# Depthwise stage, expert stage and masked convolution of a four-layer network: units turned later, filter taps dealt anew, statistics and mask steps placed elsewhere

## The chip, the core and the metric

The kernel runs on one core of a Trainium2 chip. The metric is the device time of one execution in microseconds (us), as a median of runs. The engines are TensorE (PE in the rows, PEld its weight load, PEq its sequencer), VectorE (DVE), ScalarE (ACT), GpSimd (POOL) and SyncE (SP); each works through its own queue in order and waits on semaphores.

## The reference

Four layers work on `x` of 4 images, 64 channels, 64 by 64 pixels. Each adds a convolution part and an expert part, each behind a normalisation over the channels (`_ln_c`, `_ln_t`). The change touches the end of this piece:

```python
x = x + _L1_conv_ref(_ln_c(x), L1_conv_w1, L1_conv_w3, L1_conv_w5, L1_conv_w_proj)
t = _to_tokens(x)
t = t + _L1_ffn_ref(_ln_t(t), ...)
x = _from_tokens(t, x)
x = x + _L2_conv_ref(_ln_c(x), L2_conv_weight, L2_conv_bias)
```

`_L1_conv_ref` puts the four pixels of each 2 by 2 square into 256 channels of a 32 by 32 picture, filters each channel by itself with one weight, with a 3 by 3 and with a 5 by 5 filter, and mixes the 768 results with `w_proj`. `_L1_ffn_ref` lets each of 32 experts choose 8 tokens of an image. `_L2_conv_ref` sets every 32 by 32 tile whose largest value is under 1e-6 to zero and makes a full 3 by 3 convolution.

## The kernel before

X lies as tokens on the 128 partitions. Every stage is a block with its own semaphores and a barrier of all engines behind it. Inside a block the order is that in which each engine's program is written.

`wavelet_conv`: 16 units of X are turned on TensorE (`w_product`) and evacuated by ScalarE into `half`; units 0 to 7 belong to images 0 and 1, units 8 to 15 to images 2 and 3. ScalarE also makes 14 diagonal matrices, one for each tap that TensorE takes. For each of four images there is a "low" and a "high" half of the channels. Low half: TensorE begins the five-wide filter with 5 taps (`begin_low`, into `w_conv`), VectorE adds the other 20 (`low`), TensorE makes the three-wide filter (`three_wide`, 18 matmuls, two records each), ScalarE reads it out (`conv_out`). High half: VectorE makes 5 taps of the five-wide filter (`head`) and the 9 of the three-wide (`three`); for the other 20 ScalarE makes a scaled copy (`w_scaled`, two buffers) and GpSimd adds it to `w_feats` (L990). When all five feature planes stand, TensorE mixes them (L1086, four products per image), and VectorE adds each product to X (`add_product`, during the next image's taps, and after the last tap for the last image).

`expert_choice` is called three times (e1, e2, e3). For e1 it makes the whole layer norm itself: sums on VectorE, means on ScalarE, centring on GpSimd (L114), squares on ScalarE, their sums on VectorE. For e2 the statistics come ready from `masked_conv`, and the stage begins with the scaling (`scaling`, L268). Afterwards TensorE makes the logits and VectorE takes the top 8 (L1505).

`masked_conv`: eight groups are centred and scaled. For each half (`h`) of the pairs VectorE finds the largest value per tile (`largest_of`, `largest_scaled`), TensorE turns it (`turn_largest`, L1823), VectorE reduces it (`take_by_tile`), TensorE turns again (`turn_by_tile`), VectorE makes the mask (`make_mask`), TensorE spreads it (`spread_mask`) and VectorE multiplies it into the scale (`apply_mask`). Units are turned, evacuated by ScalarE (`high`, L1770) and by VectorE (`low`, L1677), and 16 batches are convolved (`convolve`, L1850), turned back (`turn_back`, L1859), added to X (`halves`, L1685 and L1687) and prepared for e2's statistics (`centre`, `variance`). The weights are held as a rounded high part (ScalarE, L1797) and the low rest (VectorE, L1724).

## Time and profile before

| | us |
|---|---|
| three timed runs | 3532.89, 3548.12, 3547.93 |
| median of the runs | 3547.93 |
| profiled execution | 3528.54 |
| its span, first to last instruction | 3526.7 |

A row of a timeline gives the start, the duration, the engine, the line, the operation with its output and inputs, and the number of like instructions in a row; in brackets stands the idle time before it and what ended it. Times are from the start of the span.

### The profile page before, as it was taken

What the parts mean: (1) busy time and instruction counts of PE and PEld (TensorE: products, weight loads), DVE (VectorE), ACT (ScalarE), POOL (GpSimd) and SP (SyncE); (2) the same over time, 40 slices, a digit from 0 to 9 for tenths busy, and PEclk for the clock granted to TensorE, in tenths of its full rate; (3) what the DMA queues carried; (4) which work ended last, traced back from release to release, by engine and by line L of the source; (5) the groups of instructions that cost most, each with busy time, mean ns of one, the idle gap of its engine ahead of it and who ended that gap; (6) DMA issues with size and microseconds to landing.
All of it is one profiled execution on the core that took longest, in us unless ns stands there. A gap on an engine that the chain in (4) does not pass through costs nothing. (4 is left out here: it accounts for less than half of the span.)

```text
span 3526.7 us, 43940 instructions
## 1 busy us (share of the span) xinstructions
PE 2960.4 (84%) x16555; PEld 1929.7 (55%) x16555; DVE 2258.3 (64%) x3442; ACT 1209.1 (34%) x1770; POOL 1369.5 (39%) x1306
## 2 busy tenths in 40 slices
PE   6688888888888888886985585799999999999997
PEld 3377777777677777673654363244444444444445
DVE  4656666666666666666957776566666666666654
ACT  4011111111111111115534353555455455554445
POOL 1477777777777777765962201000000000000000
PEclk8888888888888878887997797699999999999999
DMA  4753333333333333320002011000000000000004
GB/s 125 162 136 105 105 104 105 105 104 105 104 104 105 105 104 104 105 87 10 0 1 63 0 36 25 1 1 1 1 1 1 1 1 1 1 1 1 1 1 105
DMA packets 147448, 196.07 MB, mean 56 GB/s; under 512 B 93540, under 2 KB 106822, under 8 KB 146823
## 3 DMA queue, kind: packets, MB, share of 16 engines
q0 software_dynamic: 55296, 151.07, 14.7%
q1 hardware_dynamic: 92039, 43.43, 5.2%
q8 instruction: 79, 1.29, 0.1%
q14 instruction: 34, 0.28, 0.0%
HBM read 172.90 MB, written 21.50 MB: 55 GB/s over the span
## 5 line engine op out<-in xcount | busy, mean ns | idle before, releaser
L668 POOL DMA_INDIRECT g_corners<-corner_table,g_index x1152 | 1094.5, 950 | 436.2 <-issue 350.6
L834 PE MATMUL g_turned<-ident,g_weighted 128*128 128x128 f32 (+1 forms) x5120 | 806.3, 330 | 153.1 <-DVE g_weighted L685 153.1
L834 PEld LDWEIGHTS g_turned<-ident,g_weighted 128*128 128x128 f32 (+1 forms) x5120 | 774.2, 233 | 220.6 <-DVE g_weighted L685 175.3
L2246 DVE TENSOR_REDUCE a_piece_max<-a_pieces 128x1 f32<-128x1024 f32 x492 | 602.1, 1224 | 359.1 <-PE a_pieces L2065 356.6
L2214 ACT ACTIVATE a_probs<-a_scores 128x1024 f32<-128x1024 f32 x512 | 503.3, 1020 | 581.0 <-PE a_scores L2141 580.4
L2097 PE MATMUL a_outs<-a_probs,a_value 128*64 128x512 f32 x2048 | 495.7, 605 | 0.0
L685 DVE TENSOR_TENSOR g_weighted<-g_corners,g_weight_now 128x2304 f32<-128x2304 f32 x128 | 327.0, 2554 | 259.0 <-DMA g_corners<-corner_table,g_index 249.6
L885 ACT ACTIVATE g_sample_t<-g_turned 128x512 f32<-128x512 f32 x128 | 76.4, 597 | 945.1 <-PE g_turned L834 945.1
L2051 POOL COPY a_value<-layer_normed 128x1008 f32<-128x1008 f32 x8 | 8.2, 1028 | 973.7 <-PE a_outs L2097 954.4
L2138 PE MATMUL a_scores<-a_query_hh,a_key 128*128 128x512 f32 x1024 | 318.0, 431 | 3.7 <-DVE a_query_hh L2257 1.9
L842 PE MATMUL g_product<-g_w_conv,g_sample_t 128*128 128x64 f32 (+1 forms) x1280 | 187.8, 284 | 107.7 <-ACT g_sample_t L887 107.7
L2097 PEld LDWEIGHTS a_outs<-a_probs,a_value 128*64 128x64 f32 x2048 | 124.3, 136 | 235.6 <-issue 228.8
L842 PEld LDWEIGHTS g_product<-g_w_conv,g_sample_t 128*128 128x128 f32 (+1 forms) x1280 | 161.6, 190 | 147.1 <-ACT g_sample_t L887 138.6
L2138 PEld LDWEIGHTS a_scores<-a_query_hh,a_key 128*128 128x128 f32 x1024 | 174.7, 190 | 89.1 <-issue 48.1
L2065 PE MATMUL a_pieces<-a_key,a_query_hh 64*128 64x512 f32 x984 | 222.3, 448 | 1.3 <-DVE a_piece_max L2246 1.3
L2065 PEld LDWEIGHTS a_pieces<-a_key,a_query_hh 64*128 64x128 f32 x984 | 92.4, 184 | 222.0 <-DVE a_piece_max L2246 212.5
L990 POOL TENSOR_TENSOR w_feats<-w_feats,w_scaled 128x1024 f32<-128x1024 f32 x80 | 188.8, 2361 | 26.7 <-ACT w_scaled L1022 21.0
L2141 PE MATMUL a_scores<-a_query_ll,a_key 64*128 64x512 f32 x1024 | 188.9, 447 | 0.0
L863 PE MATMUL m_expert_out<-m_experts,m_tok_t 65*128 65x512 f32 x256 | 153.1, 728 | 1.7 <-DVE m_scaled L756 1.7
L1283 POOL MEMSET e_inv_own<- 128x2 f32 x3 | 0.3, 99 | 358.8 <-POOLq L57 358.8
L2141 PEld LDWEIGHTS a_scores<-a_query_ll,a_key 64*128 64x128 f32 x1024 | 76.6, 186 | 94.2 <-issue 94.2
L759 DVE TENSOR_REDUCE m_mixed<-m_scaled 128x128 f32<-128x1024 f32 x64 | 122.7, 1918 | 2.2
(362 smaller groups left out, 3312.6 us busy)
## 6 DMA issues: line engine op xcount, KB each, us to landing
g_corners<-corner_table,g_index POOLq DMA_INDIRECT x1152, 2.7
corner_table<-deform_normed SPq DMA_DIRECT2D x256, 64.0 KB, 1.8
e_w<-in_L_ffn_weight_dram SPq DMA_DIRECT2D x3, 2080.0 KB
load_x<-in_x_dram SPq DMA_DIRECT2D x4, 1024.0 KB, 7.0
out_dram<-layer_normed SPq DMA_DIRECT2D x16, 256.0 KB, 2.1
e_sel<-in_sel_dram SPq DMA_DIRECT2D x3, 512.0 KB
w_proj<-in_proj_dram SPq DMA_DIRECT2D x1, 768.0 KB, 4.5
c_blocks<-in_conv_w_dram SPq DMA_DIRECT2D x1, 576.0 KB
```

Of the source, the lines that this page charges most:

```text
L668: pool.indirect_dma_start(corners[r][:, t].rearrange("p k c -> p (k c)"), None, rows[s], bass.IndirectOffsetOnAxis(ap=index_now[r][:, t:t ...
L685: dve.tensor_tensor(weighted[s % 2][:].rearrange("p n (k c) -> p k n c", c=C), corners[s][:], wt, ALU.mult) .then_inc(weighted_ready, 1)
L834: mm = pe.matmul(turned[0:part, h * P:(h + 1) * P], weighted[s % 2][:, n, at], k.ident[:], start=(n == 0), stop=(n == 3))
L842: mm = pe.matmul(product[:, 0:C], sample_t[0:part, h, :], w_conv[0:part, h, :], start=(h == 0), stop=(h == 4))
L863: mm = pe.matmul(expert_out[:, t, :], tok_t[:, (2 * a + t) * P:(2 * a + t + 1) * P], experts[:], start=True, stop=True)
L990: pool.tensor_tensor(acc, acc, scaled[:, tap % 2, :], ALU.add).then_inc(pool_done, 1)
L2065: mm = pe.matmul(out[:, e, :], query_hh[own_half(e), at:at + P], keys, start=True, stop=True)
L2097: mm = pe.matmul(outs[e * C:(e + 1) * C, :], value[:, 2 * u + e, :], probs[:, g % 4, e, :], start=(u == 0), stop=(u == STEPS - 1), skip_gr ...
L2138: pe.matmul(scores[:, r, e, :], key[n % 2][:, tiles[r][e]], query_hh[:, at], start=True, stop=False)
L2141: mm = pe.matmul(scores[:, r, e, :], key[n % 2][own_half(e), tiles[r][e]], query_ll[own_half(e), at], start=False, stop=True)
L2214: act.activation(probs[:, u % 4], scores[:, u % 2], ACT.Exp).then_inc(probs_ready, 1)
L2246: dve.tensor_reduce(piece_max[:, a, h:h + 1], banks.rearrange("p e q -> p (e q)"), AX_X, ALU.max, negate=True).then_inc(done, 1)
```

## The change

Three things are changed.

In `wavelet_conv` only units 0 to 7 are turned at the start. Units 8 and 9 are turned inside `begin_low(0)`, units 10 to 15 between the taps of `three_wide(0)`, and ScalarE evacuates them behind its first eight scaled taps. VectorE makes image 0's three-wide filter ahead of its low taps. In images 1 to 3 TensorE begins the five-wide filter with four taps, VectorE making 21; for image 3 the head has seven taps and GpSimd 18. Some ScalarE copies stand at other taps.

The statistics of e1's layer norm are made at the end of `wavelet_conv`: sums and means of 12 batches of 128x512 behind VectorE's last tap, centring of 15 on GpSimd behind its last add (into `normed`), squares on ScalarE, square sums on VectorE between the last adds; the rest follows the last add. e1 starts with the scaling, as e2 does.

In `masked_conv` the low rest of the weights goes from VectorE to GpSimd, and the mask's steps for the second half stand earlier on VectorE, and one on TensorE.

```diff
-        PE_TAPS = 5
-        HEAD_TAPS = 5
-        POOL_TAPS = K5 - HEAD_TAPS
+        PE_TAPS = (5, 4, 4, 4)
+        HEAD_TAPS = (5, 5, 5, 7)
+        POOL_TAPS = tuple(K5 - n for n in HEAD_TAPS)
...
+            for j in range(BATCHES - 1):
+                if j < AHEAD:
+                    pool.wait_ge(mean_ready, j + 1)
+                else:
+                    pool.wait_ge(own_mean_ready, j + 1 - AHEAD)
+                pool.tensor_tensor(batch_of(normed, j, C), batch_of(k.X, j, C), spread(mean[:, j]), ALU.subtract)\
+                    .then_inc(centred_ready, 1)
...
+            for u in range(BANDS):
+                half_out(u)
+            act.wait_ge(const_in, 32)
+            for n in range(K3 + max(PE_TAPS)):
+                by = weight(0, 3, n) if n < K3 else weight(0, 5, n - K3)
+                act.activation(diag[:, n, :], k.ident[:], ACT.Copy, scale=by).then_inc(diag_ready, 1)
 
             act.wait_ge(half_zero, 4)
-            act.wait_ge(half_ready, 2 * UNITS)
+            act.wait_ge(half_ready, 2 * BANDS)
...
+                if b == B // 2:
+                    act.wait_ge(half_ready, 2 * UNITS)
+                last = POOL_TAPS[b] - 1
+                for tap in range(POOL_TAPS[b]):
+                    at = through(POOL_TAPS, b) + tap
+                    if at >= 2:
+
+                        act.wait_ge(pool_done, at - 1)
+                    act.activation(square(scaled[:, at % 2, :]), window(b, 1, 5, HEAD_TAPS[b] + tap), ACT.Copy,
+                                   scale=weight(1, 5, HEAD_TAPS[b] + tap)).then_inc(scaled_ready, 1)
+                    if b == 0 and tap < BANDS:
+                        half_out(BANDS + tap)
-                    if tap in (14, 17):
-                        conv_out((tap - 14) // 3)
+                    if b < B - 1 and tap in (last - 5, last - 2):
+                        conv_out((tap - last + 5) // 3)
+                if b == B - 1:
+                    conv_out(0)
+                    conv_out(1)
...
+            def square_of(j):
+                if j < BATCHES - 1:
+                    act.wait_ge(centred_ready, j + 1)
+                else:
+                    act.wait_ge(last_centred, 1)
+                if j >= 2:
+                    act.wait_ge(square_sum_ready, j - 1)
+                act.activation(squares[:, j % 2], batch_of(normed, j, C), ACT.Square).then_inc(squares_ready, 1)
+
+            for j in range(AHEAD):
+                act.wait_ge(total_ready, j + 1)
+                act.activation(mean[:, j], total[:, j], ACT.Copy, scale=1.0 / C).then_inc(mean_ready, 1)
+            for j in range(BATCHES):
+                square_of(j)
...
+            def turn_between(b, h, tap):
+
+                after = {(0, 2): 10, (0, 4): 11, (0, 7): 12, (1, 0): 13, (1, 3): 14, (1, 6): 15}
+                if b == 0 and (h, tap) in after:
+                    turn_unit(after[h, tap])
+
+            for u in range(BANDS):
+                turn_unit(u)
...
+                        if tap == K3 - 1:
+                            mm.then_inc(conv_ready, 1)
+                        turn_between(b, h, tap)
...
                 for h in range(2):
-                    for tap in range(PE_TAPS):
+                    if b == 0:
+                        turn_unit(BANDS + h)
+                    for tap in range(PE_TAPS[b]):
...
-            for n in range(HEAD_TAPS):
+            for n in range(HEAD_TAPS[0]):
                 head(0, n)
-            dve.wait_ge(half_ready, 2 * UNITS)
+            for n in range(K3):
+                three(0, n)
             for b in range(B):
-                for n in range(LOW):
+                if b == B // 2 - 1:
+                    dve.wait_ge(half_ready, 2 * UNITS)
+                for n in range(LOW[b]):
                     low(b, n)
-                    if n < K3:
+                    if b and n < K3:
                         three(b, n)
-                    elif n < K3 + HEAD_TAPS and b + 1 < B:
+                    elif n >= K3 and n < K3 + HEAD_TAPS[(b + 1) % B] and b + 1 < B:
                         head(b + 1, n - K3)
                     if b and n in (3, 6, 8, 11):
                         add_product(b - 1, (3, 6, 8, 11).index(n))
+            for j in range(AHEAD):
+                sum_of(j)
             for m in range(ADDS):
+                for j in range(3 * m, 3 * m + 3):
+                    square_sum(j)
                 add_product(B - 1, m)
-
-
-def expert_choice(nc, k, tag, gate_dram, gate_b_dram, w1_dram, w2_dram, sel_dram, centred=None, var=None, store=None):
+                sum_of(AHEAD + m)
+                own_mean(AHEAD + m)
+            dve.wait_ge(own_mean_ready, ADDS)
+            dve.tensor_tensor(batch_of(normed, BATCHES - 1, C), batch_of(k.X, BATCHES - 1, C), spread(mean[:, BATCHES - 1]),
+                              ALU.subtract).then_inc(last_centred, 1)
+            for j in range(AHEAD, BATCHES):
+                square_sum(j)
+            dve.wait_ge(square_sum_ready, BATCHES)
+            dve.tensor_scalar(next_var[:], next_var[:], 1.0 / C, None, ALU.mult).then_inc(var_ready, 1)
+            dve.wait_ge(var_ready, 1)
+
+
...
-        if centred is None:
-            ln = layer_norm(k, buffer, named, tag, 1e-5, order=ORDER)
-
-            norm_t = ln.centred
-        else:
-
-            ln = scaling(k, buffer, named, tag, 1e-5, centred, var, ORDER)
-            norm_t = sb("norm_t", [P, TILES * C], F32)
+        ln = scaling(k, buffer, named, tag, 1e-5, centred, var, ORDER)
+        norm_t = sb("norm_t", [P, TILES * C], F32)
...
-            ln.gpsimd_centre(pool)
+            for g in range(4):
+                ln.centre_group(pool, g)
+            pool.wait_ge(weight_set, 2)
+            for i in range(2):
+                if i:
+                    pool.wait_ge(weight_low_set, 1)
+                pool.tensor_tensor(weight[half_rows(i), :, C:P], blocks[half_rows(i), :, half_rows(i)],
+                                   weight[half_rows(i), :, 0:C].bitcast(F32), ALU.subtract).then_inc(weight_low_set, 1)
+            pool.wait_ge(weight_low_set, 2)
+            for g in range(4, 8):
+                ln.centre_group(pool, g)
...
+            ln.invert(dve, 0)
+            largest_scaled(0)
             ln.sum_group(dve, 4)
             dve.wait_ge(const_in, 48)
 
             dve.memset(bias[C:P, :], 0.0).then_inc(bias_set, 1)
-            dve.wait_ge(weight_set, 2)
-            for i in range(2):
-                dve.tensor_tensor(weight[half_rows(i), :, C:P], blocks[half_rows(i), :, half_rows(i)],
-                                  weight[half_rows(i), :, 0:C].bitcast(F32), ALU.subtract).then_inc(weight_low_set, 1)
-            ln.invert(dve, 0)
-            largest_scaled(0)
+            take_by_tile(0)
             ln.sum_group(dve, 5)
-            take_by_tile(0)
+            make_mask(0)
             ln.sum_group(dve, 6)
-            make_mask(0)
-            ln.sum_group(dve, 7)
             apply_mask(0)
             dve.wait_ge(masked, 1)
             for g in range(4):
                 ln.scale_group(dve, g)
+                if g == 0:
+                    ln.sum_group(dve, 7)
...
+            largest_of(1, 0)
+            largest_of(1, 1)
+            ln.invert(dve, 1)
+            largest_scaled(1)
             for b in range(BATCHES):
                 for u in units_in(b):
                     low(u)
-                if b == 3:
+                if b == 1:
+                    take_by_tile(1)
+                if b == 2:
+                    make_mask(1)
                     apply_mask(1)
                 halves(b)
                 centre(b)
                 if b:
                     variance(b - 1)
-                if b == 0:
-                    largest_of(1, 0)
-                    largest_of(1, 1)
-                    ln.invert(dve, 1)
-                    largest_scaled(1)
-                if b == 1:
-                    take_by_tile(1)
-                if b == 2:
-                    make_mask(1)
             variance(BATCHES - 1)
...
-            act.wait_ge(margins_set, 2 * B)
...
                 convolve(2 * b)
                 if b:
                     turn_back(2 * b - 1)
+                if b == 3:
+                    spread_mask(1)
                 for u in units_in(b):
                     turn_unit(u)
                 convolve(2 * b + 1)
@@ -1881,8 +1980,6 @@
                     turn_largest(1)
                 if b == 2:
                     turn_by_tile(1)
-                if b == 3:
-                    spread_mask(1)
             turn_back(2 * BATCHES - 1)
...
```

TensorE's order at the start of `wavelet_conv` (`w_product` are the turns, `w_conv` the taps of `begin_low` and `three_wide`, the last row the products of image 0). Before:

```order
L1041 MATMUL w_product<-ident,deform_normed 128x128 x64
L1064 MATMUL w_conv<-w_half,w_diag 128x512 x10
L1055 MATMUL w_conv<-w_half,w_diag 128x512 x18
L1064 MATMUL w_conv<-w_half,w_diag 128x512 x10
L1086 MATMUL w_product<-w_proj,w_feats 128x256 x48
```

After:

```order
L1096 MATMUL w_product<-ident,deform_normed 128x128 x36
L1134 MATMUL w_conv<-w_half,w_diag 128x512 x5
L1096 MATMUL w_product<-ident,deform_normed 128x128 x4
L1134 MATMUL w_conv<-w_half,w_diag 128x512 x5
L1119 MATMUL w_conv<-w_half,w_diag 128x512 x3
L1096 MATMUL w_product<-ident,deform_normed 128x128 x4
L1119 MATMUL w_conv<-w_half,w_diag 128x512 x2
```

The 28 turns of seven units stand now between the taps of image 0, four at a time; the 36 in the first row are units 0 to 8.

VectorE's order ahead of `masked_conv`'s loop over the batches and in its first two (`c_largest`, `c_by_tile` and `c_rstd` belong to the mask of the second half, the two `c_sum_x` rows are one batch's `halves`). Before:

```order
L154 TENSOR_SCALAR c_vare<-c_var 128x64
L1685 TENSOR_TENSOR c_sum_x<-X,c_back 128x512
L1687 TENSOR_TENSOR c_sum_x<-c_sum_x,c_back 128x512
L1694 TENSOR_REDUCE c_next_total<-c_sum_x 128x8
L1696 TENSOR_SCALAR c_next_mean<-c_next_total 128x8
L1698 TENSOR_TENSOR layer_normed<-c_sum_x,c_next_mean 128x4x128
L1638 TENSOR_REDUCE c_largest<-c_centred 128x32 x2
L158 RECIPROCAL c_rstd<-c_std 128x64
L1647 TENSOR_TENSOR c_largest<-c_largest,c_rstd 128x64
```

After:

```order
L156 TENSOR_SCALAR c_vare<-c_var 128x64
L1741 TENSOR_REDUCE c_largest<-c_centred 128x32 x2
L160 RECIPROCAL c_rstd<-c_std 128x64
L1750 TENSOR_TENSOR c_largest<-c_largest,c_rstd 128x64
L1788 TENSOR_TENSOR c_sum_x<-X,c_back 128x512
L1790 TENSOR_TENSOR c_sum_x<-c_sum_x,c_back 128x512
L1797 TENSOR_REDUCE c_next_total<-c_sum_x 128x8
L1799 TENSOR_SCALAR c_next_mean<-c_next_total 128x8
L1801 TENSOR_TENSOR layer_normed<-c_sum_x,c_next_mean 128x4x128
L1754 TENSOR_REDUCE c_by_tile<-c_turned 64x2
```

The largest values of the second half stand ahead of the first batch's `halves` in place of behind its `centre`, and `take_by_tile(1)` moves from behind batch 1 to ahead of its `halves`.

GpSimd's order in `masked_conv`. Before:

```order
L114 TENSOR_TENSOR c_centred<-X,c_mean 128x1024 x8
L1628 MEMSET c_planes 128x4x2x34
L1628 MEMSET c_planes 128x4x32x2
L1628 MEMSET c_planes 128x4x2x34
L1628 MEMSET c_planes 128x4x32x2
```

After:

```order
L113 TENSOR_TENSOR c_centred<-X,c_mean 128x1024 x4
L1724 TENSOR_TENSOR c_weight<-c_blocks,c_weight 64x9x64 x2
L113 TENSOR_TENSOR c_centred<-X,c_mean 128x1024 x4
L1731 MEMSET c_planes 128x4x2x34
L1731 MEMSET c_planes 128x4x32x2
```

The two weight subtractions stand between the centrings of groups 3 and 4.

## Rows read from the trace of the kernel before

**Rows 1.** Timeline of GpSimd in `wavelet_conv`: start us, us, operation, xcount [idle before <- releaser]

```profile
1627.94 92.49 POOL L990 TENSOR_TENSOR w_feats<-w_feats,w_scaled 128x1024 f32<-128x1024 f32 x38 [17.99 <-ACT w_scaled L1022]
```

**Rows 2.** Timeline of TensorE in `wavelet_conv`

```profile
1613.38 1.34 PE L1041 MATMUL w_product<-ident,deform_normed 128*128 128x128 f32 x8 [0.18 <-ACT w_half L1000]
...
1626.69 8.95 PE L1064 MATMUL w_conv<-w_half,w_diag 128*128 128x512 f32 x20 [1.01 <-ACT w_half L1000]
...
1637.48 17.76 PE L1055 MATMUL w_conv<-w_half,w_diag 128*128 128x512 f32 x36 [1.84 <-DVE w_low_sum L1112]
...
1702.97 16.00 PE L1055 MATMUL w_conv<-w_half,w_diag 128*128 128x512 f32 x36
...
1825.68 22.95 PE L1086 MATMUL w_product<-w_proj,w_feats 128*128 128x256 f32 x96 [6.85 <-POOL w_feats L990]
```

**Rows 3.** Waits in `wavelet_conv`: engine line <- releaser: us in total, times, longest

```profile
POOL w_feats L990 <- ACT w_scaled L1022: 21.0, 5, 18.0
```

**Rows 4.** Timeline of VectorE in `wavelet_conv`

```profile
1617.00 3.94 DVE L1122 SCALAR_TENSOR_TENSOR w_high_sum<-w_half,w_dw,w_high_sum 128x1024 f32<-128x1024 f32 x3
...
1833.13 0.69 DVE L1099 TENSOR_TENSOR X<-X,w_product 128x512 f32<-128x512 f32 x1 [15.37 <-PE w_product L1086]
...
1848.67 0.69 DVE L1099 TENSOR_TENSOR X<-X,w_product 128x512 f32<-128x512 f32 x1 [4.49 <-PE w_product L1086]
```

**Rows 5.** Timeline of TensorE in `masked_conv`, first batches

```profile
1986.53 2.44 PE L1850 MATMUL c_conv<-c_planes,c_weight 128*128 128x512 f32 x9
...
1989.16 2.44 PE L1850 MATMUL c_conv<-c_planes,c_weight 128*128 128x512 f32 x9
...
1997.66 0.42 PE L1823 MATMUL c_turned<-ident,c_largest 128*64 128x128 f32 x1 [5.63 <-DVE c_largest L1647]
```

**Rows 6.** Timeline of ScalarE at the start of `wavelet_conv`

```profile
1615.42 4.19 ACT L1007 ACTIVATE w_diag<-ident,w_dw 128x128 f32<-128x128 f32 x14
...
1621.47 0.66 ACT L1000 ACTIVATE w_half<-w_product 128x256 f32 x2 [0.80 <-PE w_product L1041]
...
1626.64 2.22 ACT L1022 ACTIVATE w_scaled<-w_half,w_dw 128x1024 f32<-128x1024 f32 x2
```

**Rows 7.** Window: us, busy (x) of PE, PEld, DVE, ACT, POOL, granted clock, DMA, GB/s

```profile
1637.50:1641.50 4.00, 4.00 (x6) 1.69 (x7) 4.00 (x4) 3.40 (x3) 3.84 (x3) 0.63 0.00 0
```

**Rows 8.** Timeline of VectorE in e1, `masked_conv`'s end and e2

```profile
1850.17 1.22 DVE L105 TENSOR_REDUCE e_total<-X 128x16 f32<-128x1024 f32 x1 [0.82 <-PEq L57]
...
1888.58 0.69 DVE L1505 MAX8 e_tops<-e_logits 128x8 f32<-128x512 f32 x1 [0.17 <-ACT e_logits L1439]
...
1929.65 1.28 DVE L1544 TENSOR_TENSOR X<-X,e_pb 128x512 f32<-128x512 f32 x2
...
2093.11 0.69 DVE L1687 TENSOR_TENSOR c_sum_x<-c_sum_x,c_back 128x512 f32<-128x512 f32 x1
...
2097.07 0.17 DVE L1706 TENSOR_TENSOR layer_next_var<-c_next_square_sum,c_next_share 128x8 f32<-128x8 f32 x1
...
2099.80 9.17 DVE L268 TENSOR_TENSOR layer_normed<-layer_normed,e_rstd 128x1024 f32<-128x1024 f32 x8
...
2119.50 0.69 DVE L1505 MAX8 e_tops<-e_logits 128x8 f32<-128x512 f32 x1 [0.17 <-ACT e_logits L1439]
```

**Rows 9.** Groups by line, e1's centring: xcount | busy us, mean ns | idle before

```profile
L114 POOL TENSOR_TENSOR e_centred<-X,e_mean 128x1024 f32<-128x1024 f32 x8 | 14.9, 1900 | 26.3 <-ACT e_mean L122 26.3
```

**Rows 10.** Timelines of ScalarE and VectorE in `masked_conv`

```profile
1942.32 1.37 ACT L1797 ACTIVATE c_weight<-c_blocks 64x576 fp32r<-64x576 f32 x2
...
1948.09 3.13 DVE L1724 TENSOR_TENSOR c_weight<-c_blocks,c_weight 64x576 fp32r<-64x576 f32 x2
...
1965.10 2.47 ACT L1770 ACTIVATE c_planes<-c_turned 64x512 fp32r<-64x512 f32 x4 [1.46 <-POOL c_planes L1628]
...
1989.44 0.69 DVE L1685 TENSOR_TENSOR c_sum_x<-X,c_back 128x512 f32<-128x512 f32 x1 [4.38 <-PE c_back L1859]
...
2018.69 0.69 DVE L1685 TENSOR_TENSOR c_sum_x<-X,c_back 128x512 f32<-128x512 f32 x1 [3.90 <-PE c_back L1859]
```

More of the change, by code:

```diff
@@ L967, in square, with through, batch_of, spread @@
             return pixels.rearrange("p (y x) -> p y x", y=HH)
+        def through(taps, b):
+            return sum(taps[:b])
+        def batch_of(buf, j, width):
+            b, m = j // (BANDS // 2), j % (BANDS // 2)
+            at = (b // 2 * BANDS + 2 * m) * 8 * width
+            return buf[:, at:at + 16 * width].rearrange("p (n i c) -> p n i c", i=2, c=width)[:, :, b % 2]
+        def spread(stat):
+            return stat.unsqueeze(2).to_broadcast([P, 8, C])
         @block.sync
@@ L1108, in low, with three, head, tap_of @@
                 so_far = conv[:].rearrange("p h x -> p (h x)") if n == 0 else low_sum[:]
-                to = feats[:, b % 2, 2, 0, :] if n == LOW - 1 else low_sum[:]
-                if n == LOW - 1 and b >= 2:
+                to = feats[:, b % 2, 2, 0, :] if n == LOW[b] - 1 else low_sum[:]
+                if n == LOW[b] - 1 and b >= 2:
                     dve.wait_ge(product_ready, ADDS * (b - 1))
-                dve.scalar_tensor_tensor(out=square(to), in0=window(b, 0, 5, PE_TAPS + n), scalar=weight(0, 5, PE_TAPS + n),
+                dve.scalar_tensor_tensor(out=square(to), in0=window(b, 0, 5, PE_TAPS[b] + n), scalar=weight(0, 5, PE_TAPS[b] + n),
                                          in1=square(so_far), op0=ALU.mult, op1=ALU.add).then_inc(low_done, 1)
-            def tap_of(b, n, taps, width, done, to):
+            def three(b, n):
+                if n == 0:
+                    dve.wait_ge(head_done, through(HEAD_TAPS, b + 1))
+                if n == K3 - 1 and b >= 2:
+                    dve.wait_ge(product_ready, ADDS * (b - 1))
+                tap_of(b, n, K3, 3, three_done, K3 * b + n, feats[:, b % 2, 1, 1, :])
+            def head(b, n):
+                if n == 0 and b:
+                    dve.wait_ge(three_done, K3 * b)
+                if n == HEAD_TAPS[b] - 1 and b >= 2:
+                    dve.wait_ge(product_ready, ADDS * (b - 1))
+                tap_of(b, n, HEAD_TAPS[b], 5, head_done, through(HEAD_TAPS, b) + n, feats[:, b % 2, 2, 1, :])
+            def tap_of(b, n, taps, width, done, count, to):
                 at, by = window(b, 1, width, n), weight(1, width, n)
```

115 lines of the change are left out of this document (56 added, 59 removed).

## The prediction, made before the changed kernel ran

> **What bounds the kernel now.** The change touches three neighbouring stages: the depthwise stage `wavelet_conv` (about 1607.8 to 1849.4 us of the trace), the first expert stage e1 (to 1930.93) and `masked_conv` (1931.6 to 2097.24). Each ends with a barrier of all engines, so what each stage saves is added up.
>
> Read GpSimd's timeline in `wavelet_conv` first [rows 1]: 38 adds in 92.49 us without a gap that the view shows, 2.434 us each. The 80 adds begin at 1627.94; 80 x 2.434 = 194.7 us would end at 1822.6, and by the wait ahead of TensorE's last products (1825.68, released by GpSimd's `w_feats` [rows 2]) they end some 3 us later. The waits agree: 21.0 us in 5 waits on ScalarE's `w_scaled`, of which 18.0 are the one at the start [rows 3]. So **GpSimd sets the stage's length**. VectorE is free for 15.37 us before it takes the last products, and its last add ends at 1848.67 + 0.69 = 1849.36 [rows 4], 23.7 us after the products began.
>
> In e1 the start is a serial layer norm (sums, centring, squares). In `masked_conv` TensorE stands still between its batches for VectorE's mask of the second half: 5.63 us ahead of one small turn [rows 5].
>
> **The change part by part.**
>
> *Image 0, start of the chain.* Today ScalarE scales nothing until all 16 units are turned; its first two scalings take 2.22 us from 1626.64 [rows 6]. After the change it waits for eight units. Its 14 diagonals run from 1615.42 to 1619.61 [rows 6], so the first scaling is done at about 1620.8, and the head (five VectorE taps; three take 3.94, so 1.31 each, and the first of those three starts at 1617.00, one tap after the head begins [rows 4]) is done at 1615.7 + 5 x 1.31 = 1622.3. GpSimd can start at 1622.3 in place of 1627.94: -5.6.
>
> *Image 0, the hold.* The units left out come back as work in the middle of the chain. ScalarE's evacuation of unit 8 + t stands right behind scaling t, for t = 0 to 7; where it waits, scaling t + 1 waits behind it, and GpSimd for that. Units 8 and 9 are turned inside `begin_low(0)`, in time. Units 10 to 15 are turned between the taps of `three_wide(0)`, and that waits for VectorE's first low tap, which now stands behind all nine three-wide taps: 14 dependent taps x 1.31 from 1615.7 end at 1634.1, the low tap at 1635.4. TensorE then needs 16 of its 18 taps and 6 turns until unit 15 is out. A tap is 16.00 / 18 = 0.889 us at the 2.4 GHz level [rows 2]; a turn of one unit is at most 1.34 / 2 = 0.67, and I take 0.5 since 1.34 was paced by ScalarE [rows 2]. To this comes the slow beginning: the same 36 records take 17.76 after a wait of 1.84 us and 16.00 without [rows 2], and the granted clock of the first 4 us is 0.63, so part of it is the 1.2 GHz level [rows 7]. Sum: 1635.4 + 14.2 + 3.0 + 1.8 = 1654.4. Evacuation 0.66 and one scaling 1.1 [rows 6] put GpSimd's ninth add at 1656.5 with the hand-overs. Before it began at 1627.94 + 8 x 2.434 = 1647.4. So the hold takes 9.1 us, more than the earlier start gave. Its bounds: with no clock loss 1654.7; with every tap and turn at half speed about 1674.
>
> *Images 1 to 3.* GpSimd has 78 adds in place of 80 (-4.9; VectorE makes two more head taps for image 3). The 3 us of waits went with conv_out and the 5-tap `begin_low`, which takes 8.95 [rows 2]; with four taps it is 8.95 x 4/5 = 7.2, and I take the waits as gone. VectorE pays 5 taps x 1.2 to 1.31 = 6.3 us, beside its 15.37 us idle [rows 4]; with 12 sums of 0.6 (half of 1.22 [rows 8]) that is 13.5, so the cover is nearly used up. Without it each further us would delay the first add. GpSimd's end: 1656.5 + 70 x 2.434 = **1826.9**, against some 1825.4: +1.5. The last add then ends at 1849.36 + 1.5 = 1850.9.
>
> *The statistics at the end of the stage.* After the last add come its sum, mean, subtraction, ScalarE's square and the square sum. `masked_conv` already ends with such a chain: last add done at 2093.11 + 0.69 = 2093.80, end at 2097.24, so 3.44 [rows 8]. Two of the other square sums (0.6 each) don't fit beside it: 4.6 us, to 1855.5. GpSimd's 15 centrings of 128x512 begin behind its adds. The nearest row is 1.90 for 128x1024 [rows 9]: 0.95 each as a lower bound, 14 us, hidden in the 23.7 us of the products; 1.9 each as the upper bound, where eight-row pieces cost as much as whole groups: 28.5 us to 1855.4, which would lengthen the tail by 3. I take 0.95, the price by elements.
>
> *e1 without its own statistics.* It now starts as e2 does. From `masked_conv`'s end at 2097.24 to e2's first scaling is 2.56 us; from there to the end of e2's last top-8, 2119.50 + 0.69, is 20.4 [rows 8]. e1's own rest, from its last top-8 (1889.27) to its end (1929.65 + 1.28 = 1930.93), is 41.7 [rows 8] and unchanged. New end: 1855.5 + 2.56 + 20.4 + 41.7 = 1920.1, **-10.8** for both stages. The bounds: -4 with the dear centring and a hold 4 us longer, -14 with a hold of 6.
>
> *`masked_conv`, front.* VectorE loses two weight subtractions of 3.13 us [rows 10]; the sums of the last groups come that much earlier, and with them the centring, squaring and ScalarE's first evacuation at 1965.10, which also no longer waits for the margins (1.46 [rows 10]). I take 3.2 us, and 2.3 of it at the first add (1989.44 [rows 10]), since VectorE now takes the second half's largest values ahead of that loop.
> GpSimd makes the subtractions instead, between centrings 3 and 4. ScalarE's rounding that they need ends at 1942.32 + 1.37 = 1943.7 [rows 10]. Price of one: 1.90 x 576 / 1024 = 1.07 by elements [rows 9], or VectorE's 1.56 times 1.86 (an add of 2.434 here against 1.31 there) = 2.9. They end at 1945.8 to 1949.5. Group 4's sum, which the next centring needs, ends where VectorE's subtractions began, at 1948.0, and now later by two small operations that move ahead of it. Cost 0 to 1.5; I take 0.
> The Trainium skill ("GPSIMD Engine Reference", section "4.1 Engine selection") puts two-input elementwise work on VectorE and calls GpSimd about twice as slow, which speaks against this move. The trace agrees in kind (1.86 for the add). An estimate by that page, 2 x 3.13 = 6.3 us, would end at 1950 and make this stage's gain up to 2 us less.
>
> *`masked_conv`, batches.* From the first batch's add at 1989.44 to the fourth's at 2018.69 are 29.25 us [rows 10]. TensorE's own pace there is one convolution and turn per 1989.16 - 1986.53 = 2.63 us [rows 5], so 5.26 per batch, 15.8 for three; with the small turns 16.3. What lies between is waiting for VectorE's mask chain and the slow convolutions right behind the waits. The change runs the largest values before the loop and each later step a batch earlier. That gives 29.25 - 16.3 = 12.9. What is late next: VectorE's wait for the spread mask ahead of the third batch's halves; TensorE makes it right behind the turn that those halves need anyway, so 0 to 1 us. **-15.2** for the stage; its bounds are -10.5 (a third of the waits stays) and -17.
>
> **Sum.** -10.8 - 15.2 = -26.0. The profiled execution took 3528.54 us, so 3502.5. The median of the runs before, 3547.93, is 19.4 above it, and its three runs lie at 3533 and twice at 3548. Taken off the median: **3522**.
>
> **The rivals.**
> 1. *The hold does not bite.* If ScalarE's evacuations never wait, GpSimd runs 78 adds from 1622.3 to 1812.2, 14.7 us earlier than in my sum: 3507. Against it: the 14 dependent taps ahead of `three_wide(0)` are in the order as written. Chance 0.09.
> 2. *The mask only moves its wait.* VectorE's third batch stands at the spread mask as long as TensorE stood before; only the front's 3.2 us are left: 3547.9 - 10.8 - 3.2 = 3534. For it: the same three engines exchange the same small tiles. Chance 0.10.
> 3. *The statistics are moved, not hidden.* Each of the last four adds stands behind three square sums on VectorE, and these wait for GpSimd. At 2.434 a centring, the price of a whole add here [rows 1], the twelfth ends at 1856.1, the fourth add some 1.9 later in place of 1850.9, the fifteenth at 1863.4 and the stage at about 1865: 9.5 more, 3531. For it: GpSimd's adds cost 2.434 beside a busy VectorE, e1's centrings only 1.90. Chance 0.07.
> 4. *Slower: TensorE stays at 1.2 GHz in the depthwise stage.* One image is 7.2 + 16.0 + 22.95 = 46 us of TensorE work [rows 2] beside 20 x 2.434 = 48.7 of GpSimd. With four taps it waits more. A whole image at half speed is 92, 43 us over GpSimd: 3522 + 43 = 3565. It decides from about 52 us of TensorE work at the lower level, where the 26 are gone. Against it: behind a wait the 36 records of `three_wide` cost 1.76 us more and not 16 [rows 2], so the level came back inside that block. Chance 0.04.
> The Trainium skill ("TensorE: Matmul & The Clock Gate", section "Loop structure matters more than you think") says that long waits between matmuls drop the clock; the granted 0.63 after a wait agrees, a whole image at that level is seen nowhere here.
>
> **How the numbers follow.** My forecast has 0.70. A difference under 0.5% (17.7 us) is about what a measurement here can't tell from none; the weak ends of my own bounds (-4 and -10.5) lie there, and rivals 2 and 3: same 0.17. Faster: the rest of the forecast and rival 1, 0.79. Slower: rival 4, 0.04. The range runs from rival 1 with the largest gains, 3503, to rivals 2 and 3, 3535.
>
> **What would show it.** GpSimd's adds begin near 1622 and show waits of about 15 us in all on `w_scaled` in image 0, then none; the ninth add begins near 1656; the last add ends near 1851; e1's first scaling stands some 7 us behind that; `masked_conv` has no wait over 2 us ahead of the second half's small turns. I am wrong if the waits of image 0 are under 5 or over 25 us, if VectorE stands at `w_next_squares` between the last adds, or if TensorE's records of images 1 to 3 are long.

## The result and the profile after

The changed kernel took 3509.94 us (median of 6 runs, 3501.47 to 3517.71). The kernel before took 3540.12 in 6 runs (3532.31 to 3548.12); the first three had given 3547.93. The ratio is 0.9913, with a 95% interval of 0.9896 to 0.9930: about 30 us less, where 26 were forecast. The profiled execution took 3504.52 us with a span of 3502.6, against 3528.54 and 3526.7 before: 24.1 less.

The two spans, split at the same events (a: TensorE's first turn in `wavelet_conv`; b: e1's last add; c: the end of `masked_conv`; d: e2's last add):

| us | before | after | difference | forecast |
|---|---|---|---|---|
| up to a | 1607.90 | 1610.35 | +2.45 | 0 |
| a to b: `wavelet_conv` and e1 | 323.03 | 311.08 | -11.95 | -10.8 |
| b to c: `masked_conv` | 166.31 | 154.47 | -11.84 | -15.2 |
| c to d: e2 | 67.88 | 64.07 | -3.81 | 0 |
| behind d | 1361.6 | 1362.6 | +1.0 | 0 |

The forecast of 3502.5 for the profiled execution lies 2 us off, and part of that is luck, since the terms miss both ways: `wavelet_conv` with e1 gave 1.2 us more than forecast and e2 3.8 that were not forecast at all, `masked_conv` gave 3.4 less, and 3.5 were added outside these stages.

GpSimd's timeline of the changed kernel, through `wavelet_conv` and at two places of `masked_conv` (it answers to [rows 1]):

```profile
1624.47 4.79 POOL L1014 TENSOR_TENSOR w_feats<-w_feats,w_scaled 128x1024 f32<-128x1024 f32 x2 [12.06 <-DVE w_feats L1207]
1630.53 2.36 POOL L1014 TENSOR_TENSOR w_feats<-w_feats,w_scaled 128x1024 f32<-128x1024 f32 x1 [1.26 <-ACT w_scaled L1057]
1644.44 4.81 POOL L1014 TENSOR_TENSOR w_feats<-w_feats,w_scaled 128x1024 f32<-128x1024 f32 x2 [11.56 <-ACT w_scaled L1057]
...
1658.08 170.34 POOL L1014 TENSOR_TENSOR w_feats<-w_feats,w_scaled 128x1024 f32<-128x1024 f32 x70 [0.72 <-ACT w_scaled L1057]
1828.38 13.04 POOL L1020 TENSOR_TENSOR deform_normed<-X,w_next_mean 128x512 f32<-128x512 f32 x13
...
1933.86 2.87 POOL L1724 TENSOR_TENSOR c_weight<-c_blocks,c_weight 64x576 fp32r<-64x576 f32 x2 [2.44 <-ACT c_weight L1895]
...
1989.10 7.94 POOL L180 TENSOR_TENSOR layer_normed<-c_centred,c_rstd 128x1024 f32<-128x1024 f32 x4 [35.43 <-DVE c_rstd L1775]
```

The adds begin 14.1 us behind the first turn in place of 20.0. Then come the hold (11.56 us ahead of the fourth add) and, from the ninth add on, 70 adds in 170.34 without a gap. The centrings of 128x512 cost 13.04 / 13 = 1.00 us each. The waits in this stage (as [rows 3]):

```profile
POOL w_feats L1014 <- ACT w_scaled L1057: 14.5, 5, 11.6
```

TensorE's timeline, in `wavelet_conv` and one row from `masked_conv` (as [rows 2] and [rows 5]):

```profile
1610.35 6.62 PE L1096 MATMUL w_product<-ident,deform_normed 128*128 128x128 f32 x32 [8.24 <-PEq L57]
...
1628.46 4.52 PE L1134 MATMUL w_conv<-w_half,w_diag 128*128 128x512 f32 x10
1637.55 4.56 PE L1119 MATMUL w_conv<-w_half,w_diag 128*128 128x512 f32 x6 [4.57 <-DVE w_low_sum L1182]
...
1655.58 0.60 PE L1096 MATMUL w_product<-ident,deform_normed 128*128 128x128 f32 x4
...
1729.95 7.27 PE L1134 MATMUL w_conv<-w_half,w_diag 128*128 128x512 f32 x16 [0.69 <-ACT w_feats L1046]
...
1828.67 23.02 PE L1156 MATMUL w_product<-w_proj,w_feats 128*128 128x256 f32 x96 [4.68 <-POOL w_feats L1014]
...
1979.87 0.27 PE L1920 MATMUL c_turned<-ident,c_largest 128*64 128x128 f32 x1
```

`begin_low(0)` ends at 1632.98, `three_wide(0)` starts at 1637.55 behind a wait of 4.57 for VectorE's first low tap, and the last late unit is turned at 1655.58. `begin_low` of a later image takes 7.27 for 16 records in place of 8.95 for 20. The small turn for the second half's mask, which had waited 5.63 us, starts now with no wait.

VectorE's timeline: the end of `wavelet_conv`, e1, and the first four batches and the end of `masked_conv` (as [rows 4, 8, 10]):

```profile
1851.73 0.69 DVE L1169 TENSOR_TENSOR X<-X,w_product 128x512 f32<-128x512 f32 x1 [1.53 <-PE w_product L1156]
...
1856.74 0.23 DVE L1255 TENSOR_SCALAR layer_next_var<-layer_next_var 128x128 f32<-128x128 f32 x1
...
1859.66 9.17 DVE L270 TENSOR_TENSOR deform_normed<-deform_normed,e_rstd 128x1024 f32<-128x1024 f32 x8
...
1879.82 0.69 DVE L1598 MAX8 e_tops<-e_logits 128x8 f32<-128x512 f32 x1 [0.17 <-ACT e_logits L1532]
...
1920.15 1.28 DVE L1637 TENSOR_TENSOR X<-X,e_pb 128x512 f32<-128x512 f32 x2
...
1977.43 0.69 DVE L1788 TENSOR_TENSOR c_sum_x<-X,c_back 128x512 f32<-128x512 f32 x1 [0.24 <-PE c_back L1956]
...
1988.80 0.22 DVE L1775 TENSOR_TENSOR c_rstd<-c_rstd,c_turned 128x64 f32<-128x64 f32 x1 [1.19 <-PE c_turned L1929]
1988.94 0.68 DVE L1788 TENSOR_TENSOR c_sum_x<-X,c_back 128x512 f32<-128x512 f32 x1
...
1990.38 0.69 DVE L1797 TENSOR_REDUCE c_next_total<-c_sum_x 128x8 f32<-128x512 f32 x1
1991.10 1.80 DVE L1799 TENSOR_SCALAR c_next_mean<-c_next_total 128x8 f32<-128x8 f32 x1
1992.93 2.35 DVE L1801 TENSOR_TENSOR layer_normed<-c_sum_x,c_next_mean 128x512 f32<-128x512 f32 x1
1995.21 0.67 DVE L1807 TENSOR_REDUCE c_next_square_sum<-c_squares 128x8 f32<-128x512 f32 x1
1995.91 1.16 DVE L1809 TENSOR_TENSOR layer_next_var<-c_next_square_sum,c_next_share 128x8 f32<-128x8 f32 x1
1996.99 0.67 DVE L1788 TENSOR_TENSOR c_sum_x<-X,c_back 128x512 f32<-128x512 f32 x1
...
2075.73 0.17 DVE L1809 TENSOR_TENSOR layer_next_var<-c_next_square_sum,c_next_share 128x8 f32<-128x8 f32 x1
```

From the end of the last product's add (1852.42) to the end of the stage's last statistic (1856.97) are 4.55 us; 2.69 later e1 scales; its last top-8 ends at 1880.51 and the stage at 1921.43. In `masked_conv` the first four batches take 1996.99 - 1977.43 = 19.56 us, and three small operations of the third batch stand out with 1.80, 2.35 and 1.16 us.

The granted clock in the second half of e2, before and then after (windows as [rows 7]):

```profile
2140.00:2165.00 25.00, 22.09 (x324) 16.61 (x320) 11.71 (x20) 3.75 (x7) 0.00 (x0) 0.80 0.01 2
```

```profile
2115.00:2140.00 25.00, 20.87 (x425) 16.04 (x413) 12.83 (x26) 5.91 (x10) 0.00 (x0) 1.00 0.01 2
```

The last 25 us of e2 ran at a mean of 0.80 before and at 1.00, the 2.4 GHz level, after.

### The profile page after: what moved, and what is told of

Its sections match the earlier page's. It is cut to its first block and busy times, and to the rows that moved or that the text cites. A ratio compares the mean times of both kernels' runs of the same rounds, so it can differ in the third digit from the quotient of the medians.

```text
span 3502.6 us, 43903 instructions
## 1 busy us (share of the span) xinstructions
PE 2949.4 (84%) x16543; PEld 1924.2 (55%) x16543; DVE 2269.0 (65%) x3465; ACT 1208.6 (35%) x1779; POOL 1368.1 (39%) x1313
## 5 line engine op out<-in xcount | busy, mean ns | idle before, releaser
L1014 POOL TENSOR_TENSOR w_feats<-w_feats,w_scaled 128x1024 f32<-128x1024 f32 x78 | 184.0, 2361 | 32.0 <-ACT w_scaled L1057 14.5
```

The costliest lines, as they stand in the source:

```text
L1014: pool.tensor_tensor(acc, acc, scaled[:, at % 2, :], ALU.add).then_inc(pool_done, 1)
```

## The experiments

The table holds the stages of the kernels that ran, measured as above; "adds" are GpSimd's, from their begin to their end behind the first turn, and "last add" is VectorE's of `wavelet_conv`. The label of a run begins with e and its number; e1 and e2 without "run" stay the expert stages.

| us | up to a | adds | last add | a to b | b to c | e2 |
|---|---|---|---|---|---|---|
| before | 1607.9 | 20.0 to 217.5 | 241.5 | 323.0 | 166.3 | 67.9 |
| changed | 1610.4 | 14.1 to 218.1 | 242.1 | 311.1 | 154.5 | 64.1 |
| run 1, mask only | 1613.0 | 20.6 to 218.4 | 242.5 | 324.2 | 153.9 | 67.6 |
| run 2, wavelet and e1 only | 1619.9 | 14.1 to 218.7 | 242.3 | 311.4 | 168.4 | 68.1 |
| run 3, turn early | 1619.9 | 14.0 to 210.0 | 233.6 | 300.9 | 154.4 | 67.9 |
| run 4, turn earlier still | 1613.0 | 14.2 to 206.0 | 229.5 | 298.1 | 154.4 | 64.1 |
| run 5, turn all first | 1619.1 | 19.0 to 209.6 | 233.2 | 300.4 | 154.4 | 67.9 |
| run 6, five taps | 1612.9 | 14.2 to 220.8 | 243.8 | 316.2 | 154.0 | 67.8 |
| run 7, five head taps | 1608.7 | 14.0 to 222.8 | 247.5 | 316.2 | 152.6 | 68.0 |
| run 8, changed again | 1619.4 | 14.0 to 218.0 | 241.6 | 310.5 | 154.4 | 64.1 |
| run 9, scale late | 1620.0 | 14.0 to 218.0 | 241.6 | 310.5 | 154.7 | 63.9 |
| run 10, weights on VectorE | 1613.0 | 14.2 to 218.8 | 242.5 | 310.6 | 155.8 | 67.0 |
| run 11, more head taps | 1618.3 | 14.1 to 203.9 | 225.9 | 294.5 | 154.4 | 64.0 |
| run 12, statistics only | 1619.7 | 19.3 to 216.8 | 241.1 | 310.4 | 154.5 | 64.1 |

### The two parts apart, and the whole once more (runs 1, 2, 8)

Run 1 is the kernel before with the changed `masked_conv`; run 2 is the changed kernel with `masked_conv` as before; run 8 is the changed kernel unaltered.

> The kernel before with only masked_conv of the changed kernel. Theory: the three stages add up, so masked_conv takes 154.5 us from the end of e1 to its own end as in the changed kernel (before 166.3, -11.8), wavelet_conv and e1 together stay at 323. Rival: part of masked_conv's gain hangs on what runs ahead of it; then masked_conv comes out over 157. Second question, e2: the changed kernel's e2 took 64.1 us in place of 67.9, with a granted clock of 1.00 in place of 0.80 in its second half. If the change to masked_conv causes that, e2 is 64 here; if it is chance or hangs on the other stages, 68. Profiled execution about 3516.7, or 3513 with the short e2.

> The changed kernel with masked_conv of the kernel before. Theory: wavelet_conv and e1 from the first turn to e1's end take 311.1 us as in the changed kernel (before 323.0, -11.9), masked_conv 166.3 again. Rival: the two parts share a gain, then the sum of both single runs is not 23.8. e2: 68 if masked_conv's change had shortened it, 64 if it is the earlier stages or chance. Profiled execution about 3516.6.

> The changed kernel once more, unaltered. It tells how much of the difference of the two traces lies outside the three stages: the start of wavelet_conv has stood between 1607.9 and 1619.9 us, and e2 took 64.1 or 67.9 us, with the granted clock in its second half at 1.00 or 0.80. Theory: both belong to the single execution and not to the change, so e2 may take 68 here, while wavelet_conv and e1 take 311 and masked_conv 154.5 within 1 us. Rival: e2's 64 belongs to the changed kernel and comes again.

Against the kernel before, run 1 took 0.9974 of its time (0.9961 to 0.9987) and run 2 0.9963 (0.9947 to 0.9979). By stages the parts add up: `masked_conv` 153.9 in run 1, `wavelet_conv` with e1 311.4 in run 2, each other stage within some 2 us of its old length. e2 took 68 us in both parts and, against what was expected of run 8, 64.1 again there; two executions of one kernel don't settle whether its length belongs to the kernel or to the execution. The whole times missed too: 3529.0 for run 1's profiled execution and 3538.4 for run 2's, where 3516.7 and 3516.6 were expected. That lies outside the three stages. The time up to a was 5.1 and 12.0 us over the first trace's, and the time behind d 7.0 and 7.3. In the changed kernel and run 8, which is the same code, the time up to a moved from 1610.4 to 1619.4; over all traces it runs from 1607.9 to 1620.0, and behind d from 1361.6 to 1369.0.

### Where the late units are turned (runs 3, 4, 5)

Run 3 and run 4 take the turns out of `three_wide`:

```diff
-                        turn_between(b, h, tap)
...
             begin_low(0)
+            for u in range(BANDS + 2, UNITS):
+                turn_unit(u)
             three_wide(0)
```

That is run 3; run 4 also turns units 8 and 9 ahead of `begin_low(0)` and 10 between its halves (then `BANDS + 3` above). Run 5 turns and evacuates all 16 units at the start:

```diff
-            for u in range(BANDS):
+            for u in range(UNITS):
                 turn_unit(u)
...
+            for u in range(BANDS, UNITS):
+                half_out(u)
...
-                    if b == 0 and tap < BANDS:
-                        half_out(BANDS + tap)
```

> Units 10 to 15 are turned right behind begin_low(0), ahead of three_wide(0), in place of between its taps; all else as in the changed kernel. Theory: GpSimd's waits of 14.5 us in image 0 come from the turns standing behind three_wide's start. TensorE is idle from 22.6 us to 27.2 us behind the first turn, so unit 10 comes 9 us earlier: waits on w_scaled fall from 14.5 to about 4.5, the ninth add begins 38 us behind the first turn in place of 47.7, the stage is 10 us shorter. Rival: VectorE's chain (low taps of image 1 waited 20.3 us for begin_low) becomes the bound, or conv_out comes late because three_wide(0) starts 10 us later; then the stage gains 5 us or less and GpSimd waits again at the ends of the images.

> As the run before, and units 8 and 9 both ahead of begin_low(0), unit 10 between its halves, 11 to 15 behind it. Theory: no evacuation of image 0 holds GpSimd; the 78 adds run from 14.1 us behind the first turn without a wait: 14.1 + 78 x 2.434 = 204.0 for the end of the adds in place of 218.1, the stage 14 us shorter, the kernel about 14 us (0.4%) faster than the changed one, profiled execution about 3490. Rival: VectorE or the products bound the stage: under 8 us.

> The changed kernel with all 16 units turned at the start again, as before the change; nothing is turned or evacuated inside image 0. Theory: where the six late units stand, they cost GpSimd more than the earlier start gives. The adds begin again about 20 us behind the first turn and wait no more: 20.0 + 78 x 2.43 to 2.46 = 209.9 to 211.9 for their end in place of 218.1, so wavelet_conv is 6 to 8 us shorter than in the changed kernel. Rival: the late turning is a gain by itself; then the adds end later than 218 and the stage is up to 6 us longer.

GpSimd's timelines, first of run 3, then of run 4, then of run 5:

```profile
1633.93 4.78 POOL L1014 TENSOR_TENSOR w_feats<-w_feats,w_scaled 128x1024 f32<-128x1024 f32 x2 [11.93 <-DVE w_feats L1202]
1641.39 2.35 POOL L1014 TENSOR_TENSOR w_feats<-w_feats,w_scaled 128x1024 f32<-128x1024 f32 x1 [2.68 <-ACT w_scaled L1057]
1646.19 77.85 POOL L1014 TENSOR_TENSOR w_feats<-w_feats,w_scaled 128x1024 f32<-128x1024 f32 x32 [2.45 <-ACT w_scaled L1057]
```

```profile
1627.19 9.67 POOL L1014 TENSOR_TENSOR w_feats<-w_feats,w_scaled 128x1024 f32<-128x1024 f32 x4 [12.16 <-DVE w_feats L1203]
1638.65 180.32 POOL L1014 TENSOR_TENSOR w_feats<-w_feats,w_scaled 128x1024 f32<-128x1024 f32 x74 [1.79 <-ACT w_scaled L1057]
```

```profile
1638.09 92.54 POOL L1014 TENSOR_TENSOR w_feats<-w_feats,w_scaled 128x1024 f32<-128x1024 f32 x38 [16.91 <-ACT w_scaled L1059]
1731.28 97.44 POOL L1014 TENSOR_TENSOR w_feats<-w_feats,w_scaled 128x1024 f32<-128x1024 f32 x40 [0.65 <-ACT w_scaled L1059]
```

In run 3 the ninth add begins at 1646.19 + 5 x 2.43 = 1658.4, 38.4 behind the first turn (47.7 in the changed kernel), and the two stages are 10.2 us shorter. In run 4 one wait of 1.79 is left, and they are 13.0 shorter; it ran at 0.9881 (0.9861 to 0.9901) of the kernel before. Run 5 settles what the late turning is worth as it was built: without it the adds begin 5 us later and still end 8.5 us **earlier**. It costs more than it gives. That is read from the stages: run 5 ran at 0.9898 (0.9882 to 0.9915), an interval that overlaps the changed kernel's. Run 4 keeps the early start without the hold. By its stages it is 13 us better than the changed kernel; the two timed intervals (0.9861 to 0.9901, and 0.9896 to 0.9930) still overlap a little.

### The taps (runs 6, 7, 11)

Run 6 sets `PE_TAPS = (5, 5, 5, 5)`, run 7 `HEAD_TAPS = (5, 5, 5, 5)`; run 11 is run 4 with `HEAD_TAPS = (5, 6, 6, 7)`.

> The changed kernel with five taps on TensorE in every image, as before, VectorE making 20. Theory: the fourth tap's move takes away the waits of GpSimd behind conv_out; begin_low is 1.8 us longer in images 1 to 3, and GpSimd's 70 adds in a row get waits of 1 to 3 us in all. Rival: GpSimd runs ahead of nothing that hangs on begin_low, the waits went because the copies stand at other taps; then the adds end at 218 as now, and the four-tap part of the change is worth nothing.

> The changed kernel with five head taps and 20 adds for the last image too. Theory: GpSimd sets the stage's length, so two adds more at its end make it 2 x 2.43 = 4.9 us longer (last add 247.0 us behind the first turn in place of 242.1). Rival: VectorE or TensorE bound the end, then less than 2 us.

> The early turning of run e4 with a sixth head tap on VectorE for images 1 and 2, so that GpSimd makes 76 adds in place of 78. Theory: GpSimd still sets the length, VectorE has 11.9 us of waits for begin_low to give: the adds end 4.9 us earlier, the stage is 3 to 5 us shorter than in e4, 293 to 295 us for wavelet_conv and e1. Rival: VectorE (36 taps of 1.2 to 1.3 us and four adds per image, 46 to 48 us, against 19 adds of 2.43, 46.2) becomes the bound: under 2 us, and the last low tap ends behind GpSimd's last add.

Four views: the waits in run 6, GpSimd's timeline in run 6, a window of run 6 in the second half of e1, and then GpSimd's timeline in run 7 and the waits in run 11:

```profile
POOL w_feats L1014 <- ACT w_scaled L1057: 17.2, 7, 11.9
```

```profile
1661.27 114.38 POOL L1014 TENSOR_TENSOR w_feats<-w_feats,w_scaled 128x1024 f32<-128x1024 f32 x47 [0.73 <-ACT w_scaled L1057]
1777.08 7.24 POOL L1014 TENSOR_TENSOR w_feats<-w_feats,w_scaled 128x1024 f32<-128x1024 f32 x3 [1.43 <-ACT w_scaled L1057]
```

```profile
1905.00:1929.00 24.00, 21.07 (x316) 15.96 (x315) 11.73 (x20) 3.14 (x6) 0.00 (x0) 0.80 0.01 2
```

```profile
1656.28 175.22 POOL L1014 TENSOR_TENSOR w_feats<-w_feats,w_scaled 128x1024 f32<-128x1024 f32 x72 [0.72 <-ACT w_scaled L1057]
```

```profile
POOL w_feats L1014 <- ACT w_scaled L1057: 5.1, 5, 1.7
```

With five taps the waits return at the ends of the images: 17.2 in all against 14.5. The adds end 2.8 later and the last add comes 1.7 later, so the four taps on TensorE are worth 1.7 to 2.8 us. (The two stages are 5.1 us longer, but 3.4 of these lie behind the last add, where e1's second half ran at a granted clock of 0.80 as the window shows.) The two adds more in run 7 end 4.7 later, 2 x 2.43 less 0.1: GpSimd sets the length. Run 11 takes two adds away again, but its adds end only 2.1 earlier than run 4's: it has 5.1 us of waits in five places, against 1.8 in one place. The stages are 3.6 us shorter than in run 4; the other 1.5 are TensorE's last products, which took 20.96 us at a granted clock of 1.00 in place of 22.48 at 0.93. The timed runs (0.9882, 0.9859 to 0.9905) can't tell it from run 4, since the times outside these stages move more than that.

### `masked_conv` (runs 9, 10)

Run 9 adds `pool.wait_ge(half_added, 4)` ahead of GpSimd's scaling of the second half; run 10 gives the weight subtraction back to VectorE, ahead of `take_by_tile(0)`.

> The changed kernel, with GpSimd's scaling of the second half's four groups in masked_conv held until VectorE has made the first half-add of the fourth batch. From the first to the fourth batch the changed kernel takes 19.6 us where 16.3 were forecast, and three small VectorE operations of the third batch take 1.80, 2.35 and 1.16 us beside GpSimd's scaling, in place of 0.17, 0.69 and 0.17. Theory: GpSimd's running instruction keeps VectorE's next one of a certain kind from starting. Then these three are short again, the first to the fourth batch take 16.0 to 16.5 us, and the same kinds are stretched in the fourth batch; the stage as a whole changes by less than 2 us. Rival: the third batch is slow for another reason (the mask's wait, the clock); then its operations stay long.

> The changed kernel with the low rest of the weights subtracted on VectorE again, ahead of take_by_tile(0). Theory: the move to GpSimd is worth its whole 3.1 us at the front: the first half-add comes 58 to 59 us behind e1's end in place of 56.0, masked_conv takes about 157.5. Rival: the gain of the front comes from the margins' wait and the other order alone; then less than 1 us.

The fourth batch of run 9 on VectorE, and GpSimd's scaling there:

```profile
2005.47 0.60 DVE L1800 TENSOR_SCALAR c_next_mean<-c_next_total 128x8 f32<-128x8 f32 x1
2006.10 2.35 DVE L1802 TENSOR_TENSOR layer_normed<-c_sum_x,c_next_mean 128x512 f32<-128x512 f32 x1
...
2009.08 1.16 DVE L1810 TENSOR_TENSOR layer_next_var<-c_next_square_sum,c_next_share 128x8 f32<-128x8 f32 x1
```

```profile
2004.14 7.93 POOL L180 TENSOR_TENSOR layer_normed<-c_centred,c_rstd 128x1024 f32<-128x1024 f32 x4 [41.38 <-DVE c_sum_x L1789]
```

The third batch is clean in run 9 (0.17, 0.69, 0.17 for the same three), the first to the fourth batch take 16.8 in place of 19.56, and the stretched operations stand now in the fourth, where GpSimd scales. The stage is as long as before the edit (154.7): the stretch moves with the scaling, and this move doesn't get rid of it. What the stage would take without the stretch no run shows. In run 10 the first half-add comes 58.36 behind e1's end in place of 56.0, so the move to GpSimd gives 2.4 us at the front; at the end of the stage 1.3 are left, less than the 3.1 expected.

### The statistics alone (run 12)

Run 12 is run 5 with five taps and five head taps in every image.

> The changed kernel with the filter work dealt as before: all units turned at the start, five taps on TensorE and five head taps in every image. What is left of the change ahead of masked_conv is the statistics at the end of wavelet_conv, VectorE's three-wide filter of image 0 ahead of its low taps, and the places of ScalarE's copies. Theory: the single steps add up, -8.5 for the turning, +2.8 and +4.7 for the taps: the adds end 217.1 us behind the first turn (before 217.5, changed 218.1), and wavelet_conv with e1 takes 309 to 311.5 (before 323.0, changed 311.1), so that the whole gain of these two stages is the statistics'. Rival: the statistics need the time that the new dealing makes (VectorE's idle 15 us), then the stage's end behind the last add is longer by 3 us or more.

GpSimd's timeline of run 12, the first 35 adds and the first 13 centrings:

```profile
1638.96 85.19 POOL L1014 TENSOR_TENSOR w_feats<-w_feats,w_scaled 128x1024 f32<-128x1024 f32 x35 [17.21 <-ACT w_scaled L1059]
...
1836.50 13.04 POOL L1020 TENSOR_TENSOR deform_normed<-X,w_next_mean 128x512 f32<-128x512 f32 x13
```

The adds end at 216.8 (before 217.5), and `wavelet_conv` with e1 takes 310.4, as in the changed kernel. So the gain of these two stages, 12 us, is the statistics': it lies behind the last add, from which e1's end is 323.0 - 241.5 = 81.5 us away before and 310.4 - 241.1 = 69.3 in run 12. As it was built, the new dealing of units and taps nets about nothing: at the adds' end 8.5 are lost by the late turning, 2.8 and 4.7 won by the taps. Run 12 ran at 0.9924 (0.9895 to 0.9953).

## Why the prediction came out as it did

**The start and the hold: right.** The ninth add was forecast at 1656.5 and began at 1658.08, in an execution that was 2.45 later at a: 1655.6 on the old scale. The waits summed to 14.5 where about 15 were forecast. Run 3 and run 5 show the cause: TensorE's place for the turns, not ScalarE or GpSimd.

**The rest of the adds: right.** 70 adds without a gap; 1826.9 forecast, 1828.42 - 2.45 = 1826.0 measured. Run 6 shows that the four taps took the waits away, and by how much.

**The statistics: right.** The centrings cost 1.00 each, beside 0.95 by elements and 1.9 as the upper bound. The tail was 4.55 (4.6 forecast), the way to the first scaling 2.69 (2.56), e1 from there to its last top-8 20.85 (20.4), its rest 40.9 (41.7).

**`masked_conv`'s front: right in size, with a shifted share.** ScalarE's first evacuation came 3.45 earlier, counted from e1's end (3.2 forecast), the first half-add 2.5 (2.3). The weight subtraction on GpSimd cost 2.87 / 2 = 1.43 us each, between my bounds of 1.07 and 2.9, and ended at 1936.73, before group 4's sum.
One reading behind the upper bound was wrong: VectorE's 3.13 us [rows 10] are not two subtractions of 1.56. The first took 0.75 and the second 2.35. Beside the second ran GpSimd's centring of group 4, and it ended 0.6 us behind that. VectorE's second subtraction and GpSimd's centring, before:

```profile
1948.87 2.35 DVE L1724 TENSOR_TENSOR c_weight<-c_blocks,c_weight 64x576 fp32r<-64x576 f32 x1
```

```profile
1948.26 2.33 POOL L114 TENSOR_TENSOR c_centred<-X,c_mean 128x1024 f32<-128x1024 f32 x1 [6.94 <-ACT c_mean L122]
```

So about half of the 3.13 us that left VectorE was work and half was a stretch of the same kind as in the batches below. The Trainium skill's factor of about two ("GPSIMD Engine Reference", section "4.1 Engine selection") is borne out by this operation: 1.43 on GpSimd against 0.75 on VectorE, 1.9 times.

**`masked_conv`'s batches: the step that was mis-sized.** "29.25 - 16.3 = 12.9" gave 9.7. TensorE's waits ahead of the mask's three small turns, 5.63, 1.52 and 2.34 us before, vanished as said, and the wait for the spread mask cost VectorE 1.19 us. (That the mask's earlier steps are the cause is read from these rows; no run takes them back alone.) What the prediction left out is GpSimd's scaling of the second half. It starts right behind `apply_mask(1)`, and three VectorE operations beside it took 1.80, 2.35 and 1.16 in place of 0.17, 0.69 and 0.17: 4.3 us in all. In the kernel before the same scaling ran, for its first half, while VectorE waited 3.90 us for TensorE ahead of 2018.69 [rows 10], and only one operation was stretched. GpSimd's and VectorE's timelines there:

```profile
2014.88 7.49 POOL L178 TENSOR_TENSOR layer_normed<-c_centred,c_rstd 128x1024 f32<-128x1024 f32 x4 [49.81 <-DVE c_rstd L1672]
```

```profile
2020.86 1.53 DVE L1696 TENSOR_SCALAR c_next_mean<-c_next_total 128x8 f32<-128x8 f32 x1
```

By these rows the wait that the change removed had been a cover. Run 9 shows that the stretch goes where the scaling goes.
The Trainium skill ("SBUF — State Buffer", section "Who interferes with whom") says that VectorE and GpSimd share a pair of ports as an exclusive lock, held for a whole instruction, that two inputs in SBUF or a two-port mode need it, and that a reduction never does. The trace agrees: the reductions between the stretched operations keep 0.67 to 0.69 us, the half-add with one input in PSUM 0.68.

**e2: not foreseen.** Its 3.8 us go with the granted clock of its second half, 1.00 against 0.80. The prediction counted e2 as unchanged. What decides between the levels stays open: e2 took 63.9 to 64.1 in six traces and 67.0 to 68.1 in eight, both executions of the changed kernel among the short ones, and run 3 and run 5, with the same e2 and the same `masked_conv`, among the long ones. That it belongs to the change isn't shown.

**The level of the median.** 3522 was 26 below a median of three runs, two of them near 3548. With six runs the kernel before stood at 3540. The difference was forecast within its interval (26.0; 0.9913 is 30.8, with 24.8 to 36.8), the level was 12 too high. The times up to a and behind d, which differ by up to 12 and 7 us between the traces (by 9.0 and 0.4 between the two of the changed kernel), are large enough to account for it.

**The rivals.** The hold that doesn't bite (3507) lies nearest to the median, but by the trace it isn't what happened. The mask's moved wait, the exposed statistics and TensorE at 1.2 GHz for whole images did not come: 1.19 us of wait, a tail of 4.55, and 16.00 us for `three_wide` in images 1 to 3 as before.

## What to carry to other kernels

Work that is moved off the start of a chain is better put where the engine that does it is idle: TensorE stood still for 4.57 us right ahead of the block into which the late turns were put, and turning there gave 10 us (run 3), and 13 with units 9 and 10 moved forward too (run 4). When waits are removed, look what ran under them: GpSimd's scaling was hidden by VectorE's wait, and appeared as 4.3 us of stretched operations once that was gone. The mean of a row can hide such a stretch: 3.13 us for two like subtractions were 0.75 and 2.35. A change of several edits is judged stage by stage between fixed events; the whole time moved by 30 us here while one of its edits lost 8.5.

## What the runs showed that was not expected

The same code up to the first turn took 1607.9 to 1620.0 us in fourteen traces, and that behind e2 1361.6 to 1369.0. An expert stage has two lengths some 4 us apart, with the granted clock of its second half at 0.80 or 1.00. It isn't e2 alone: e3, whose instructions behind its top-8 are the same in every kernel here, takes 45.2 to 45.4 us from its last top-8 to its last add in five traces, at a mean granted clock of 0.92, and 49.7 to 50.2 in nine, at 0.83, which is most of the difference in the time behind d. And a VectorE operation on 128x8 values, 0.17 us by itself, takes up to 1.80 us beside a GpSimd instruction of 1.9.
